# Query windows in one copy, the last destination in its own column, and sums transposed before the reciprocal

**Profile.** One profiled execution on the slowest core, in us unless ns is written; L12 is line 12 of the kernel. 1 busy time (PEld: TensorE's weight loads), 2 busy tenths in 40 slices (PEclk: granted clock), 3 DMA queues, 4 the chain that ended last, 5 costly groups with the idle time before them and its releaser, 6 DMA issues. The chain is left out here.

```text
span 4872.5 us, 47694 instructions
## 1 busy us (share of the span) xinstructions
PE 4104.4 (84%) x13931; PEld 2444.4 (50%) x13931; DVE 1501.3 (31%) x3448; ACT 890.8 (18%) x2359; POOL 914.6 (19%) x913
## 2 busy tenths in 40 slices
PE   6669889999999999999988997999577777748594
PEld 3335445555555555555546774555355555534362
DVE  6661000010010001001133334222366666646103
ACT  2100001011010000100023332223133333311121
POOL 4777700000000000000000000000355555500202
PEclk8889999999999999999989998999687888867797
DMA  6894332322222232223320001444666667612232
GB/s 227 281 265 118 93 70 78 104 95 95 94 95 96 84 104 95 95 95 102 102 77 1 0 0 48 132 126 125 204 204 205 205 204 207 203 49 77 71 102 74
DMA packets 370757, 572.58 MB, mean 118 GB/s; under 512 B 76882, under 2 KB 321867, under 8 KB 367326
## 3 DMA queue, kind: packets, MB, share of 16 engines
q1 hardware_dynamic: 265234, 401.32, 26.2%
q0 software_dynamic: 53312, 116.35, 8.1%
q10 hardware_dynamic: 52033, 52.89, 3.8%
HBM read 453.59 MB, written 117.04 MB: 117 GB/s over the span
## 5 line engine op out<-in xcount | busy, mean ns | idle before, releaser
L1393 POOL DMA_INDIRECT c_rows<-kv_dram,c_idx x416 | 425.5, 1023 | 3223.0 <-ACT c_idx L1493 2832.1
L784 PE MATMUL bank<-a_ring,hr 128*128 128x448 f32 (+1 forms) x2100 | 818.1, 551 | 90.3 <-DMA a_ring<-a_dram 87.4
L784 PEld LDWEIGHTS bank<-a_ring,hr 128*128 128x128 f32 (+1 forms) x2100 | 405.2, 194 | 496.9 <-issue 470.3
L698 DVE SCALAR_TENSOR_TENSOR g_scratch<-bank,b_hh,g_scratch 128x448 f32<-128x448 f32 x70 | 47.9, 684 | 1600.3 <-PE bank L809 1600.3
L784 PE MATMUL bank<-a_ring,x 128*128 128x448 f32 (+1 forms) x1400 | 533.8, 542 | 2.9 <-ACT x L490 2.9
L1601 PE MATMUL bank<-c_q_win,c_selT 128*128 128x256 f32 x832 | 288.3, 473 | 208.6 <-DMA c_q_win<-q_dram 205.2
L421 POOL DMA_INDIRECT a_dram<-wt,addr x416 | 410.4, 987 | 195.8 <-issue 111.9
L784 PEld LDWEIGHTS bank<-a_ring,x 128*128 128x128 f32 (+1 forms) x1400 | 265.5, 191 | 267.0 <-issue 263.1
L809 PE MATMUL bank<-hT,w_hh 128*128 128x448 f32 x840 | 350.7, 540 | 2.9 <-DVE g_scratch L702 2.9
L1601 PEld LDWEIGHTS bank<-c_q_win,c_selT 128*128 128x128 f32 x832 | 163.7, 225 | 298.1 <-DMA c_q_win<-q_dram 203.6
L1613 PE MATMUL bank<-c_sel,c_msg 128*128 128x128 f32 x1664 | 251.8, 315 | 35.2 <-DVE c_msg L1512 34.5
(11 more groups left out here) (330 smaller groups left out, 4515.2 us busy)
## 6 DMA issues: line engine op xcount, KB each, us to landing
a_ring<-a_dram SPq DMA_DIRECT2D x140, 1120.0 KB, 5.4
c_q_win<-q_dram SPq DMA_DIRECT2D x416, 112.0 KB
kv_dram<-tab SPq DMA_DIRECT2D x25, 1792.0 KB
a_dram<-zero_row SPq DMA_DIRECT2D x7, 5600.0 KB, 19.7
a_ring<-a_dram ACTq DMA_DIRECT2D x35, 1120.0 KB, 9.5
said<-kw_dram SPq DMA_DIRECT2D x37, 512.0 KB
x_w<-in_L_ffn_w_dram SPq DMA_DIRECT2D x16, 1024.0 KB
g_scratch<-kw_dram SPq DMA_DIRECT2D x19, 512.0 KB, 7.4
```

What stands on the lines that cost most here:

```text
L784: mm = pe.matmul(agg_bank[n % 2][f][:, 0:CH], hr[l % 2][0:m, t, f * P:(f + 1) * P], ring[0:m, (n * KGS + g) % AG, t % KG, :], start=(t == ...
L1393: pool.indirect_dma_start(out=rows[:, u, k, :], out_offset=None, in_=kv_dram, in_offset=bass.IndirectOffsetOnAxis(ap=idx[:, u * 4 + k:u * ...
```

**Starting point.**

| | before |
|---|---|
| median of 3 runs | 4873.87 us (4873.45 to 4880.46) |
| profiled execution, its own time | 4874.32 us |
| profiled execution, its span | 4872.5 us |
| granted TensorE clock, mean | 0.911 |
| TensorE busy | 4104.4 us (84%) |
| VectorE busy | 1501.3 us (31%) |
| ScalarE busy | 890.8 us (18%) |
| GpSimd busy | 914.6 us (19%) |

**Computes.**

```python
def _L1_gnn_ref(h, ..., node_type, etype, row_idx, col_idx):
    ...
    q_att = jnp.einsum('nhd,rhde->rnhe', q, relation_att)
    v_msg = jnp.einsum('nhd,rhde->rnhe', v, relation_msg)
    aw_q_edge = q_att[etype, col_idx]
    msg_edge = v_msg[etype, row_idx]
    attn_score = jnp.sum(aw_q_edge * k[row_idx], axis=-1)
    score = attn_score * (relation_pri[etype] / SQRT_DK)
    m = jax.ops.segment_max(score, col_idx, num_segments=n)
    ex = jnp.exp(score - m[col_idx])
    denom = jax.ops.segment_sum(ex, col_idx, num_segments=n)
    alpha = ex / denom[col_idx]
    agg = jax.ops.segment_sum(alpha[..., None] * msg_edge, col_idx, num_segments=n)
    ...
```

**Modification.** The query window becomes one copy of 128 rows from the tile's first destination, with no row of its own for the last. The selection keeps the true distance of each destination from the tile's first, and `s.last` now holds the distance of the last destination (at most 127). ScalarE copies columns 1 to 127 of each tile's sums into the window, and takes the border columns from column 0 and from the dynamic column `last`. In the softmax the reciprocal on 64 x 128 elements and the product after it go; the exponentials and the sums are both transposed by TensorE, and VectorE takes the reciprocal on 128 x 64 and multiplies straight into `alpha`, one step later than before. In `phase_borders` a tile's last column counts once, and is not counted where the tile has a single destination.

```diff
--- before.py
+++ after.py
@@ -28,7 +28,7 @@
 NPAD = 3200
 QUADS, BT, BEHIND = 8, 16, 6
 EB, ITERS = ET // BT, ET // (4 * QUADS)
-S_STEPS = 9
+S_STEPS = 7
 SPRAY = 112
 ACTIVATION, SP = mybir.EngineType.Activation, mybir.EngineType.SP
 PAD_DST = 3348
@@ -662,13 +662,12 @@
 
             def borders():
                 dve.wait_ge(lasted, 1)
-                dve.tensor_scalar(s.last[:, :], s.bank[7][0:1, :], float(QROWS - 1), None, ALU.min).then_inc(bordered, 1)
+                dve.wait_ge(windowed, 4)
                 dve.tensor_copy(ends_f[:, 0:ET, 1], s.bank[7][0:1, 0:ET]).then_inc(bordered, 1)
-                dve.tensor_tensor(base_f, dst_e, s.bank[7][:, :], ALU.is_equal).then_inc(bordered, 1)
-                dve.wait_ge(windowed, 4)
+                dve.tensor_tensor(base_f[0:1, 0:ET], s.bank[7][0:1, 0:ET], ends_f[:, 0:ET, 0], ALU.subtract).then_inc(bordered, 1)
+                dve.wait_ge(bordered, 2)
+                dve.tensor_scalar(s.last[:, 0:ET], base_f[0:1, 0:ET], float(P - 1), None, ALU.min).then_inc(bordered, 1)
                 dve.wait_ge(bordered, 3)
-                dve.scalar_tensor_tensor(out=s.dst_rel[:, :], in0=base_f, scalar=float(P - 1), in1=s.dst_rel[:, :], op0=ALU.mult, op1=ALU.max).then_inc(bordered, 1)
-                dve.wait_ge(bordered, 4)
                 dve.sem_inc(edges_done, 1)
 
             def add_biases():
@@ -1346,11 +1345,12 @@
         score, alpha = sb("score", [P, 2, BT * HEADS]), sb("alpha", [P, 2, BT * HEADS])
         key = sb("key", [BT * HEADS, 2, P])
         same, pen = sb("same", [BT * HEADS, P + 1]), sb("pen", [BT * HEADS, P + 1])
-        fwd, seg, shifted, ex, total, alphaT = (sb(n, [BT * HEADS, P]) for n in ("fwd", "seg", "shifted", "ex", "total", "alphaT"))
+        fwd, seg, shifted, ex, total = (sb(n, [BT * HEADS, P]) for n in ("fwd", "seg", "shifted", "ex", "total"))
+        share = sb("share", [P, BT * HEADS])
         names = ("up", "zeroed", "idx_ready", "sel_ready", "turned", "selT_ready", "q_done", "prod_done", "red_done", "score_t", "s_step",
-                 "ex_done", "alpha_t", "alpha_ready", "msg_done", "agg_done", "win_done", "w_step", "stat_step")
+                 "ex_done", "alpha_t", "alpha_ready", "msg_done", "agg_done", "win_done", "w_step", "stat_step", "share_done")
         (up, zeroed, idx_ready, sel_ready, turned, selT_ready, q_done, prod_done, red_done, score_t, s_step,
-         ex_done, alpha_t, alpha_ready, msg_done, agg_done, win_done, w_step, stat_step) = (s.sem("c_" + n) for n in names)
+         ex_done, alpha_t, alpha_ready, msg_done, agg_done, win_done, w_step, stat_step, share_done) = (s.sem("c_" + n) for n in names)
         row_in = [s.sem(f"c_row_in{u}") for u in range(QUADS)]
         q_in = [s.sem(f"c_q_in{k}") for k in range(8)]
         key_in = [s.sem(f"c_key_in{k}") for k in range(2)]
@@ -1410,16 +1410,13 @@
                         sp.dma_start(key[h * BT:(h + 1) * BT, k, :], s.dst_dram[bass.ds(j * (2 * BT) + k * BT, BT), :]).then_inc(key_in[k], 16)
                 if u % 2 == 0:
                     regs[0] = load_columns(nc, SP, s.base, j * (QUADS * 4) + u * 4, 8, N - 1)
-                    regs[1] = load_columns(nc, SP, s.last, j * (QUADS * 4) + u * 4, 8, QROWS - 1)
                 for k in range(4):
                     slot = (u * 4 + k) % 8
                     if k % 2 == 0:
                         wait(sp, q_done, j * (QUADS * 2) + (u * 2 + k // 2 - 3))
-                    sp.dma_start(q_win[0:SPRAY, slot, :], q_dram[bass.ds(regs[0][slot], SPRAY), :]).then_inc(q_in[slot], 16)
-                    sp.dma_start(q_win[SPRAY:P - 1, slot, :], q_dram[bass.ds(regs[0][slot] + SPRAY, P - 1 - SPRAY), :]).then_inc(q_in[slot], 16)
-                    sp.dma_start(q_win[P - 1:P, slot, :], q_dram[bass.ds(regs[1][slot], 1), :]).then_inc(q_in[slot], 16)
-
-            regs = [None, None]
+                    sp.dma_start(q_win[:, slot, :], q_dram[bass.ds(regs[0][slot], P), :]).then_inc(q_in[slot], 16)
+
+            regs = [None]
             sp.wait_ge(up, 3)
             sp.dma_start(agg_dram[0:NPAD].rearrange("(p t) n -> p t n", p=P), aggT[:, 0, 0:D].unsqueeze(1).to_broadcast([P, NT, D])).then_inc(zeroed, 16)
             for u in range(QUADS):
@@ -1442,31 +1439,30 @@
                 wait_own(act, s, red_done, j * QUADS + u)
                 act.copy(idx[:, g * 8:(g + 1) * 8], s.rel_idx[:, bass.ds(j * (QUADS * 4) + (u * 4 + 24), 8)]).then_inc(idx_ready, 1)
 
-            def write_windows(j, u, base):
+            def write_windows(j, u, base, last):
 
                 for h in range(2):
                     wait(act, agg_done, j * (QUADS * 2) + (2 * (u - BEHIND) + h + 1))
                     bank = agg_bank[h][:, :].rearrange("p (k f n) -> p k f n", k=2, f=FH)
+                    at = j * (QUADS * 8) + 2 * (u * 4 - BEHIND * 4 + 2 * h)
                     for k in range(2):
                         i = u * 4 - BEHIND * 4 + 2 * h + k
                         wait(act, w_step, j * (QUADS * 4) + i)
-                        act.copy(aggT[:, :, bass.ds(base[(i % 8)] + 1, P - 2)], bank[:, k, :, 1:P - 1]).then_inc(w_step, 1)
-                    for k in range(2):
-                        ends = edge_cols[:, :, bass.ds(j * (QUADS * 8) + 2 * (u * 4 - BEHIND * 4 + 2 * h + k), 2)]
-                        i = act.copy(ends, bank[:, k, :, 0:P:P - 1])
-                    i.then_inc(win_done, 1)
+                        act.copy(aggT[:, :, bass.ds(base[i % 8] + 1, P - 1)], bank[:, k, :, 1:P]).then_inc(w_step, 1)
+                        act.copy(edge_cols[:, :, bass.ds(at + (2 * k + 1), 1)], bank[:, k, :, bass.ds(last[i % 8], 1)])
+                    act.copy(edge_cols[:, :, bass.ds(at, 4)][:, :, 0:4:2], bank[:, :, :, 0].rearrange("p k f -> p f k")).then_inc(win_done, 1)
 
             def exponent(j, u):
 
                 k = u // 4 - 1
                 wait(act, s_step, j * (2 * S_STEPS) + (S_STEPS * k + 5))
                 act.copy(stat[:, bass.ds(j * 2 + k, 1), 0:2], seg[:, 0:P:P - 1].unsqueeze(1)).then_inc(stat_step, 1)
+                wait(act, alpha_t, j * 2 + k)
                 act.activation(ex[:, :], shifted[:, :], ACT.Exp).then_inc(ex_done, 1)
 
-            def place_alpha(j, u):
+            def keep_sums(j, u):
                 k = u // 4 - 1
-                wait(act, alpha_t, j * 2 + (k + 1))
-                act.copy(alpha[:, k % 2, :], s_bank[:, P:P + BT * HEADS]).then_inc(alpha_ready, 1)
+                wait(act, s_step, j * (2 * S_STEPS) + (S_STEPS * k + 7))
                 act.copy(stat[:, bass.ds(j * 2 + k, 1), 2:4], total[:, 0:P:P - 1].unsqueeze(1)).then_inc(stat_step, 1)
 
             def step(j, u, part):
@@ -1481,15 +1477,16 @@
                     if part == "first" and u == BEHIND:
                         act.wait_ge(zeroed, 16)
                     if u % 2 == 0:
-                        regs[0] = load_columns(nc, ACTIVATION, s.base, j * (QUADS * 4) + (u - BEHIND) * 4, 8, N - 1)
-                    write_windows(j, u, regs[0])
+                        base[:] = load_columns(nc, ACTIVATION, s.base, j * (QUADS * 4) + (u - BEHIND) * 4, 8, N - 1)
+                        last[:] = load_columns(nc, ACTIVATION, s.last, j * (QUADS * 4) + (u - BEHIND) * 4, 8, P - 1)
+                    write_windows(j, u, base, last)
                 if has_batch(u, part):
                     if u % 4 == 0:
                         exponent(j, u)
                     if u % 4 == 1:
-                        place_alpha(j, u)
-
-            regs = [None]
+                        keep_sums(j, u)
+
+            base, last = [], []
             act.copy(idx[:, :], s.rel_idx[:, 0:QUADS * 4]).then_inc(idx_ready, 4)
             turn_selection(0, 0)
             every_step(act, step)
@@ -1554,10 +1551,15 @@
                 found(j, k, 6)
                 wait(dve, stat_step, j * 4 + 2 * k)
                 dve.tensor_tensor_scan(total[:, ::-1], pen[:, P:0:-1], fwd[:, ::-1], -BIG, ALU.add, ALU.max).then_inc(s_step, 1)
-                found(j, k, 7)
-                dve.reciprocal(fwd[:, :], total[:, :]).then_inc(s_step, 1)
-                found(j, k, 8)
-                dve.tensor_tensor(alphaT[:, :], ex[:, :], fwd[:, :], ALU.mult).then_inc(s_step, 1)
+
+            def divide(j, u):
+
+                k = u // 4 - 1
+                n = BT * HEADS
+                wait(dve, alpha_t, j * 2 + (k + 1))
+                dve.reciprocal(share[:, :], s_bank[:, P + n:P + 2 * n]).then_inc(share_done, 1)
+                wait(dve, share_done, j * 2 + (k + 1))
+                dve.tensor_tensor(alpha[:, k % 2, :], s_bank[:, P:P + n], share[:, :], ALU.mult).then_inc(alpha_ready, 1)
 
             def step(j, u, part):
                 if has_next(u, part):
@@ -1565,6 +1567,8 @@
                         select(j + 1, 0)
                     else:
                         select(j, u + 1)
+                if has_batch(u, part) and u % 4 == 2:
+                    divide(j, u)
                 if has_messages(u, part):
```

(12 more changed lines are left out.)

**Outcome.** New time over old: 0.9549, so faster.

| | before | after |
|---|---|---|
| median | 4876.34 us (4873.45 to 4880.46, 4 runs) | 4657.2 us (4652.38 to 4659.97, 4 runs) |
| ratio after / before | | 0.9549, 95% interval 0.9532 to 0.9565 |
| profiled execution, span | 4872.5 us | 4650.6 us |
| row gathers of the attention stage, start of the first to end of the last | 3444.75 to 4261.12: 816 us | 3445.20 to 4038.35: 593 us |

The kernel became 219 us faster. The difference lies between the first and the last row gather of the attention stage: 816.4 - 593.2 = 223 us; what comes before and behind it agrees within 1 us.

The account below looks back on a forecast made before the run. The prediction took the sync queue's issue of three copies per window to bound the attention stage. 26 x (32.8 - 25.6) = 187 us less gave 4874 - 187 = 4687 us, between 4625 and 4765.

Parts of the forecast that it names:

- The queue as what sets the pace: Attention stage: sync queue sets the pace; three copies per window, 16 x 1.51 = 24.2 us of a 32.8 us period.
- register loads and waits for free slots: Sync queue, attention stage: these fill the 32.8 us period beyond 24.2 us of window copies and 2.0 us of key copies.
- Softmax, ScalarE and borders as terms too small to count: Softmax saves VectorE about 0.5 us a period; ScalarE has room; borders gain about 1 us, which doesn't count.
- The period before, 32.8 us: Attention stage: time from one set of key copies to the next, 3800.08 to 3832.90; 26 periods, about 853 us.
- The period after, 25.6 us: Attention stage: four resources near 22 us don't overlap fully, so a period takes 25.6 us; 187 us less in all.
- None of them falls much: Attention stage, per period: TensorE 23.3 us, VectorE 21.9, DMA engines 23.0 and GpSimd 21 stay nearly as they are.
- The DMA engines 90% busy: Attention stage after the change: DMA engines busy 90% of the 25.6 us period.
- The way to the other side: Attention stage: one 128-row copy spreads worse or ScalarE delays turned selection; 0.3 us more a step, 4905 us; chance 0.03.

**Why the prediction was right, and where its terms were off.**

**Main cause.** The stage was held by the issue time of the sync queue: twelve copies a step, and two loads of eight registers in every two steps. With one copy per window and one load the kernel took 4657.2 us. With three copies and two used loads put back into the otherwise changed kernel it took 4876.4 us, 1.0002 (0.9993 to 1.0012) of the kernel before. So the whole of the 219 us lies there: 9 us between one copy and two, 175 between two and three, and 35 for the second load. The queue's own waits say the same: none with three copies, 47.0 us with two, 235.0 us with one.

**The queue as what sets the pace: right.** The trace of before already accounted for it. A round of two periods took 61.8 us from key copy to key copy (3709.14 to 3770.95 us), and the queue issued in nearly all of it: 32 windows at about 1.49 us, the keys at 1.7 and 2.0, four gaps for register loads of 1.7, and one gap of 3.8 before the loop starts again. The prediction filled the rest of its period with "register loads and waits for free slots"; there were no such waits. What it took for them was the gap before the loop starts again.

**Softmax, ScalarE and borders as terms too small to count: right, but for a reason to be precise about.** With the queue as limit they are worth nothing measurable (the 1.0002 above). With the queue out of the way the changed kernel with the old end of the softmax took 4672.2 us, 15 us more. How much of that is VectorE's is open, since ScalarE paused 4.0 to 5.3 us once a round in that kernel and not in the changed one. The prediction priced VectorE's saving at 0.5 us a period; the records give 0.945 + 0.28 - 0.554 - 0.22 = 0.45.

**The period before, 32.8 us: too long.** A period is four steps, from one set of key copies to the next, and a round is two of them. It was read between two neighbouring sets of key copies. That half of a round holds the loop-end gap of 3.8 us, and the other half, 29.1 us, doesn't. The stage took 816.4 / 26 = 31.4 us a period. This oversized the start by 1.4 us.

**The period after, 25.6 us: the term most off.** It came out at 593.2 / 26 = 22.8 us. The prediction scaled the busy time of TensorE, VectorE, the DMA engines and GpSimd to 21 to 23 us a period and added some 3 us because they wouldn't overlap fully. Three steps of that failed together. The scale of 32.8 us inflated every resource's need by 4%. "None of them falls much" was wrong for two of them: TensorE's need fell from 0.725 x 31.4 = 22.8 to 0.82 x 22.8 = 18.7 us as its granted clock rose from 0.81 to 0.97, and the DMA engines' from 0.68 x 31.4 = 21.4 to 0.89 x 22.8 = 20.3 us, for the same rows, since a window in one copy takes less of them per megabyte than in parts. And the four resources overlapped better than was assumed: GpSimd issued 285 gathers in 400 us, one in 1.40 us, which is its own time for one (1.08 + 0.30). Its need rose from the 21 us of the prediction to 16 x 1.38 = 22.1 us and is nearly all of the period of 22.8. With a quarter of the gathers left out the kernel took 4617.2 us, 40 us less, so the gathers are the nearest limit that a run shows, though that kernel moves fewer bytes too.

**The DMA engines 90% busy: met, by luck.** They were at 0.89. The prediction had 23.0 of 25.6 us and the trace has 20.3 of 22.8: both terms were off by the same share.

**The two errors partly cancelled, which is luck.** 1.4 us too much before and 2.8 us too much after left a saving of 7.2 us a period where 8.6 was measured, 187 us forecast against 219 us; the result lies in the range.

**The way to the other side didn't come.** The prediction feared that one copy of 128 rows spreads worse over the DMA engines, or that ScalarE's added work delays each step. One copy of 128 rows did not spread worse: 29.1% of the engines for 38.24 MB, against 34.8% for 38.26 MB in copies of 112 and 16 rows. The Trainium skill, page "DMA: Bandwidth & Descriptors", section "Why a DMA increments its semaphore by 16 and not by 1", says that a DMA uses the largest number of engines up to 16 that divides the slowest dimension on both sides, and that a tile of 128 partitions goes over 16. By that rule one copy of 128 rows spreads over as many engines as a copy can, and the trace agrees in that it is no dearer; no run here shows the count of engines. ScalarE's added copies and load brought no such loss: it was busy 94.62 of 200 us, and with them and the old work of the queue the kernel took 4876.4 us, as before.

**What to carry to other kernels.**

Add up a queue's issue time like an engine's: copies, register loads and the gap at the loop's end, over a whole round of the loop and not between two neighbouring marks. Many small copies cost next to nothing while the queue's sum stays under the next limit, and nearly all of their price falls due once it passes it: 9 us for the second copy here and 175 for the third. Ask for the queue's own waits too: where a queue waits for nothing while an engine waits for its copies, the queue sets the pace, and here the trace of the kernel before said so. When a limit is removed, take the next one from busy time plus its fixed gaps over the true mean period, and expect TensorE to need less as its clock comes back (0.81 to 0.97 here). When an experiment's edit touches an engine's loop, look for new pauses on that engine before its time is read as the price of the edit.

**What the runs showed of the hardware that was not expected.**

- **A gap at the loop's end.** In the kernel before the queue paused 3.2 to 4.1 us once a round, between its last window copy and the first key copy:

```profile
3766.93 0.23 SPq L1420 DMA_DIRECT2D c_q_win<-q_dram  x1
3770.95 1.71 SPq L1410 DMA_DIRECT2D c_key<-dst_dram  x4
```

  In the changed kernel the pause at that place was 0.6 to 0.7 us, and the instruction queue moved 5 packets from 3500 to 3900 us where it had moved 35. With two copies per window it moved 6 and the pause was 0.6 to 0.7 us; with three it moved 35 or 36 and the pause was 2.8 to 3.8 us. The Trainium skill, page "Runtime: NRT & Kernel Launch", section "Instruction fetch mechanics", says that a taken branch whose target is outside the fetched window has to fetch it first. By that rule, the trace agrees: the loop with 96 copies pauses, and those with 64 or 32 don't. Before there are 11 such pauses between the loop's rounds, 41.1 us in all; at 0.6 us each they would be 6.8, so some 34 us of the queue's time hang on it. No run took it away alone, so its own share of the 175 us between three copies and two is open. ScalarE showed a like pause, 4.0 to 5.3 us once a round, in the changed kernel with the old end of the softmax, where the instruction queue moved 44 packets in these 400 us.
- **A register load isn't free on a queue.** One load of eight registers widened the gap between window copies from 1.09 to 1.70 us, and four of them a round, with no copy more, cost the kernel 35 us.
- **Copies in parts take more of the DMA engines than the same bytes in one,** 0.91% against 0.76% of the engines per megabyte (34.8 / 38.26 in two parts and 29.1 / 38.24 in one, from 3500 to 3900 us; with three parts, in the kernel before, it is 24.4 / 27.46 = 0.89%).
